# Spreading the inputs over four row groups at once, with the projection in two column groups

**Profile.** The page is one execution under the profiler, slowest core; times in us unless marked ns, Lnnn a source line. Parts: engine busy times, 40 slices in busy tenths (PEclk is TensorE's granted clock), DMA queues, the critical chain, the costliest instruction groups (busy, mean ns, idle before and its releaser), DMA issues. The chain is left out here.

```text
span 4865.4 us, 93550 instructions
## 1 busy us (share of the span) xinstructions
PE 4755.4 (98%) x27759; PEld 2959.0 (61%) x27759; DVE 3632.3 (75%) x4913; ACT 2955.6 (61%) x7734; POOL 3267.7 (67%) x2739
## 2 busy tenths in 40 slices
PE   7999999999999999999999999999999999999999
PEld 4666666666656666666666566666666666666565
DVE  4777777777777777777777777777777777777776
ACT  6665566566656655665666566556665665665565
POOL 5666666666666666666666666666666666666666
PEclk8999999999999999999999999999999999999999
DMA  3112221221221112212211211122122112211221
GB/s 118 65 67 71 75 69 63 82 71 63 71 79 67 67 69 78 69 63 79 72 66 67 81 68 67 67 80 69 63 77 75 65 67 76 73 67 64 82 69 64
DMA packets 192940, 348.00 MB, mean 72 GB/s; under 512 B 33296, under 2 KB 99856, under 8 KB 192800
## 3 DMA queue, kind: packets, MB, share of 16 engines
q1 hardware_dynamic: 192928, 347.86, 20.7%
HBM read 111.01 MB, written 33.82 MB: 30 GB/s over the span
## 5 line engine op out<-in xcount | busy, mean ns | idle before, releaser
L969 DVE CUSTOM_DVE_ANT_0 st<-px,st,lim 128x1024 f32<-128x1024 f32 x2032 | 2635.6, 1339 | 743.9 <-PE px L432 487.4
L786 POOL TENSOR_TENSOR tap<-tap,later 128x512 f32<-128x512 f32 x786 | 1023.3, 1302 | 57.6 <-ACT later L598 16.4
L365 PE MATMUL wb<-xt,win 128*128 128x256 f32 x4192 | 998.3, 387 | 13.1 <-DMA win<-in_w_in 13.1
L446 PE MATMUL py<-st,lhc 128*32 128x512 f32 x8208 | 988.4, 599 | 1.7 <-DVE yt_lo L984 1.6
L365 PEld LDWEIGHTS wb<-xt,win 128*128 128x128 f32 x4192 | 771.2, 191 | 150.1 <-issue 46.7
L432 PE MATMUL px<-stack,cf 32*128 32x512 f32 x4096 | 749.9, 443 | 66.5 <-DVE st L969 47.2
L598 ACT ACTIVATE later<-wb,wc 128x256 f32<-128x256 f32 x1572 | 646.7, 503 | 0.0
L432 PEld LDWEIGHTS px<-stack,cf 32*128 32x128 f32 x4096 | 303.0, 183 | 414.4 <-DVE st L969 246.3
L446 PEld LDWEIGHTS py<-st,lhc 128*32 128x32 f32 x8208 | 214.2, 109 | 498.1 <-issue 492.4
L811 POOL TENSOR_TENSOR xn<-xn,grow 128x1024 f32<-128x1024 f32 x129 | 307.4, 2383 | 294.9 <-ACT xn L625 294.9
L795 POOL TENSOR_TENSOR nmean<-sums 128x1 f32<-128x1 f32 x129 | 24.9, 193 | 710.9 <-ACT xn L614 710.9
(11 more groups left out here) (106 smaller groups left out, 7021.8 us busy)
## 6 DMA issues: line engine op xcount, KB each, us to landing
stack<-xhi SPq DMA_DIRECT2D x1032, 128.0 KB, 2.0
stack<-xn SPq DMA_DIRECT2D x516, 128.0 KB, 2.1
xt<-in_xT SPq DMA_DIRECT2D x66, 512.0 KB, 4.1
res<-in_xtok SPq DMA_DIRECT2D x129, 256.0 KB, 2.6
out<-res SPq DMA_DIRECT2D x129, 256.0 KB, 2.2
sg<-in_xT SPq DMA_DIRECT2D x128, 256.0 KB, 3.0
win<-in_w_in SPq DMA_DIRECT2D x2, 1024.0 KB, 8.8
st<-in_w_out SPq DMA_DIRECT2D x1, 2048.0 KB, 7.8
```

Of the source, the lines that this page charges most:

```text
L365: mm = nc.tensor.matmul(wb[bank][:, part * CH:(part + 1) * CH], win[:, kd, blk * P:(blk + 1) * P], xt[:, kd, :], start=(kd == 0), stop=(kd ...
L446: mm = nc.tensor.matmul(py[g * BSET:(g + 1) * BSET, h * HALF:(h + 1) * HALF], lhc[p][:, g, t, :], state(t, g)[:, h * HALF:(h + 1) * HALF], ...
L786: nc.gpsimd.tensor_tensor(acc, acc, later[q % 2][tap - 1][:, :, :, 0:n].rearrange("p k n x -> p (k n) x"), ALU.add)\
L969: nc.vector._custom_dve(ADD_SAT, out=state(t, g), in0=px[i % 2][:], in1=before, s0=lim[p][:, 0, col:col + 1], s1=lim[p][:, 1, col:col + 1] ...
```

**Timings so far.**

| what | value |
| --- | --- |
| time, median of 3 | 4866.08 us (4864.91 to 4866.89) |
| the profiled execution | 4867.29 us, span 4865.4 us, granted clock 0.995 |
| PE busy | 4755.4 us, 98% |
| PEld (weight loads) busy | 2959.0 us, 61% |
| DVE busy | 3632.3 us, 75% |
| ACT busy | 2955.6 us, 61% |
| POOL busy | 3267.7 us, 67% |
| DMA | 20.7% of the 16 engines' span, 192940 packets, 348.00 MB |

**Computes.**

```python
xr, gate = jnp.split(x @ W_in.T, 2, axis=-1)          # x: (128, 128, 512), W_in: (2048, 512)
xr = xr + t_emb[:, None, :]
xc = silu(depthwise_conv4(xr) + b_conv)               # (128, 128, 1024)
xn = (xc - mean) / sqrt(var + 1e-05) * ln_g + ln_b
Bm, Cm, dt = jnp.split(xn @ W_xproj.T, 3, axis=-1)    # 16 columns each
dt = jnp.tanh(dt @ W_dt.T + b_dt) * 0.01
Ad = 1.0 + dt * (-jnp.tanh(A_log))
Bd = Bm * jnp.minimum(jnp.linalg.norm(xn, axis=-1, keepdims=True), 1.0)
def step(h, inputs):                                  # h: (batch, 16, 1024), 128 steps
    ad, bd, xt, ct = inputs
    h = jnp.clip(h * ad[:, :, None] + bd[:, :, None] * xt[:, None, :], -10.0, 10.0)
    return (h, jnp.einsum('bd,bdh->bh', ct, h))
y = scan(step) + D * xn
out = x + (y * silu(gate)) @ W_out.T
```

**Patch.** A pair's four spread matmuls (two items by two halves of 512 columns) take four different groups of 32 rows; before, both halves of an item used the same rows. For that `stack` holds the halves of a row on different partitions, `wd` holds every coefficient twice, and its transposition goes in two parts, "wt0" and "wt1", with eight transposes in place of four. `cf` has one buffer in place of two. The stacking takes 32 DMAs a tile in place of 12, of the same bytes.

The projection to 48 columns has `xct` as the moving operand, in two column groups that run beside each other, and one more matmul with a doubled identity sums and turns the result. It isn't split around the first input block any more. The squares of the deviations go to `xct`, not to `xhi`; ScalarE makes the high part of U before the tanh. For j = 1 the coefficients are turned ahead of the last output product, as for j = 0.

```diff
 HALVES = {
     0: ["tr0", "xp", "ou", "ga0", "ga1"],
-    1: ["tr1", "xrA", "xrB", "sm", "wt"],
+    1: ["tr1", "xrA", "xrB", "sm", "wt0", "wt1"],
 }
...
+            def high_parts(U, t):
+                for q in range(2):
+                    for h in range(2):
+                        src = xhi[64 * q + t:64 * q + 64:TS, h * HALF:(h + 1) * HALF].bitcast(F32)
+                        sp.dma_start(st32[64 * h:64 * h + 64:2, t, q, :], src.unsqueeze(1).to_broadcast([2 * NB, 2, HALF]))\
+                            .then_inc(stacked[t], 16)
+            def low_parts(U, t, src):
+                for q in range(2):
+                    for h in range(2):
+                        sp.dma_start(st32[64 * h + 1:64 * h + 64:4, t, q, :],
+                                     src[64 * q + t:64 * q + 64:TS, h * HALF:(h + 1) * HALF]).then_inc(stacked[t], 16)
...
-            def project_bcd(half, U, p, j, c):
-                for blk in range(4 * half, 4 * half + 4):
-                    mm = nc.tensor.matmul(wb[bank][:, 0:NPROJ], xct[:, blk, :], wxg[:, blk, :],
-                                          start=(blk == 0), stop=(blk == KI - 1))
+            def project_parts(U, j, c):
+                for i in range(KI // 2):
+                    for g in range(2):
+                        mm = nc.tensor.matmul(wb[bank][HROWS * g:HROWS * (g + 1), 0:P], wxw[:, (2 * i + g) * NPROJ:(2 * i + g) * NPROJ + HROWS], xct[:, 2 * i + g, :],
+                                              start=(i == 0), stop=(i == KI // 2 - 1), tile_position=(0, HROWS * g))
+                mm.then_inc(xp_parts, 1)
+            def project_sum(U, j, c):
+                pe.wait_ge(xp_copied, U + 1)
+                nc.tensor.matmul(wb[bank][:, P:P + NPROJ], xps[:], idn2[:], start=True, stop=True).then_inc(bank_ready[bank], 1)
...
-                for h in range(2):
-                    for i in range(2):
-                        rows = slice(32 * (g0 + i), 32 * (g0 + i) + 32)
-                        mm = nc.tensor.matmul(px[i][:, h * HALF:(h + 1) * HALF], cf[p][rows, t, :],
-                                              stack[rows, t, h * HALF:(h + 1) * HALF], start=True, stop=True,
-                                              tile_position=(32 * (g0 + i), 0))
-                        if h == 1:
-                            mm.then_inc(x_done, 1)
+                for i in range(2):
+                    for h in range(2):
+                        rows = slice(64 * h + 32 * i, 64 * h + 32 * i + 32)
+                        mm = nc.tensor.matmul(px[i][:, h * HALF:(h + 1) * HALF], cf[rows, t, q, :], stack[rows, t, q, :],
+                                              start=True, stop=True, tile_position=(64 * h + 32 * i, 0))
+                    mm.then_inc(x_done, 1)
...
-                        project_bcd(0, U, 1 - j, j, c)
+                        project_parts(U, j, c)
                         input_blocks(f"xrA.{j}", q, 0, f, c)
-                        project_bcd(1, U, 1 - j, j, c)
                         turn_yg(0, T, 1 - j)
                         turn_yg(1, T, 1 - j)
+                        project_sum(U, j, c)
                         input_blocks(f"xrA.{j}", q, 1, f, c)
...
                         project_out(2, T, j, c)
-                        if j == 0:
-                            turn_coefs(U, j, c)
+                        turn_coefs(U, j, c)
                         project_out(3, T, j, c)
-                        if j == 1:
-                            turn_coefs(U, j, c)
...
-                        turn_wd(U, j, c)
+                        turn_wd(0, j, c)
                         gate(1, 1, KD, T, j, c)
+                        turn_wd(1, j, c)
...
             def square_deviations(U, p):
                 act.wait_ge(mean_done, U + 1)
-                for t in range(TS):
-                    act.wait_ge(stacked[t], 48 * U)
-                nc.scalar.activation(xhi[:].bitcast(F32), xn[p][:], ACT.Square, bias=nmean[:], accum_out=ssq[:]).then_inc(ssq_done, 1)
+                act.wait_ge(xp_parts, U + 1)
+                nc.scalar.activation(xct[:].rearrange("p k x -> p (k x)"), xn[p][:], ACT.Square, bias=nmean[:], accum_out=ssq[:]).then_inc(ssq_done, 1)
...
                         square(U, 1 - j)
+                        high_part(U, 1 - j)
                         tanh_dt(U, j, c)
                         expand(U)
                         scale_taps(f"xrB.{j}", q + 1, f, c)
                         copy_out(T, j, j, c)
-                        high_part(U, 1 - j)
                         silu_gate(0, T, j, c)
                         high_coefs(U, j, c)
-                        copy_coefs(U, 1 - j, j, c)
+                        copy_coefs(0, U, j, c)
                         if j == 0:
                             silu_tile(0, f, 0, c)
                         silu_gate(1, T, j, c)
+                        copy_coefs(1, U, j, c)
...
                             if m == 1:
-                                projections(U, j, c)
                                 low_yg(0, T)
                                 low_yg(1, T)
+                                projections(U, j, c)
```

More of the change, by code:

```diff
@@ L47 @@
 PAIRS = ITEMS // 2
+HROWS = P // 2
 HALVES = {
     0: ["tr0", "xp", "ou", "ga0", "ga1"],
-    1: ["tr1", "xrA", "xrB", "sm", "wt"],
+    1: ["tr1", "xrA", "xrB", "sm", "wt0", "wt1"],
 }
@@ L55 @@
 BEFORE = {0: ["first0", "first2", "tr0.1", "xp.1", "xrB.1"],
-          1: ["first1", "first3", "tr1.1", "xrA.1", "sm.1", "wt.1"]}
+          1: ["first1", "first3", "tr1.1", "xrA.1", "sm.1", "wt0.1", "wt1.1"]}
 AFTER = {0: ["ou.0"], 1: []}
@@ L90, in build @@
         wo_lo = sb("wo_lo", [P, KI, DM], F32R)
-        wxg = sb("wxg", [P, KI, NPROJ])
+        wxw = sb("wxw", [P, KI * NPROJ + HROWS - NPROJ])
+        wxg = wxw[:, 0:KI * NPROJ].rearrange("p (k x) -> p k x", k=KI)
+        idn2 = sb("idn2", [P, NPROJ])
+        xps = sb("xps", [P, P])
         wc = sb("wc", [P, KI, TAPS])
@@ L120, in build @@
         xhi = sb("xhi", [P, DI], F32R)
-        stack = sb("stack", [P, TS, DI], F32R)
+        stack = sb("stack", [P, TS, 2, HALF], F32R)
         dx = [sb(f"dx{p}", [P, DI]) for p in range(2)]
@@ L140, in build @@
         lim = [sb(f"lim{p}", [P, 2, ITEMS]) for p in range(2)]
-        wd = sb("wd", [P, TS, NG * NB, 4], F32R)
-        cf = [sb(f"cf{p}", [P, TS, P], F32R) for p in range(2)]
+        wd = sb("wd", [P, TS, 2, 2, 2 * NB, 4], F32R)
+        cf = sb("cf", [P, TS, 2, P], F32R)
         lhc = [sb(f"lhc{p}", [P, NG, TS, BSET]) for p in range(2)]
@@ L199, in build @@
         yt_low = sem("yt_low")
+        xp_parts = sem("xp_parts")
+        xp_copied = sem("xp_copied")
         x3_step = sem("x3_step")
@@ L219, in build @@
         STORED0 = 16
+        STACKED = 16 * 8
         def state(t, g):
@@ L252, in build @@
         block = ctx.enter_context(nc.Block())
+        st32 = stack[:].bitcast(F32)
         @block.sync
@@ L265, in load_gate @@
                 sp.dma_start(xg, xT[c][:, :, t * P:(t + 1) * P]).then_inc(xg_loaded, 16)
-            def stack_part(U, t, part, src):
-                st32 = stack[:].bitcast(F32)
-                sp.dma_start(st32[part:P:4, t, :], src[t:P:TS, :]).then_inc(stacked[t], 16)
             def stack_high(U, t):
@@ L275, in stack_high @@
                 apart(sp)
-                for part in (0, 2):
-                    stack_part(U, t, part, xhi[:].bitcast(F32))
+                high_parts(U, t)
+            def high_parts(U, t):
[9 more added lines that the diff above has]
+                                     src[64 * q + t:64 * q + 64:TS, h * HALF:(h + 1) * HALF]).then_inc(stacked[t], 16)
             def stack_first(U, p):
@@ L287, in stack_first @@
                 for t in range(TS - 1):
-                    stack_part(U, t, 1, xn[p])
+                    low_parts(U, t, xn[p])
             def stack_last(U, p):
                 stack_high(U, TS - 1)
-                stack_part(U, TS - 1, 1, xn[p])
+                low_parts(U, TS - 1, xn[p])
             def load_temb(s):
@@ L328, in _ @@
             for t in range(TS):
-                for part in (0, 2):
-                    stack_part(0, t, part, xhi[:].bitcast(F32))
+                high_parts(0, t)
             sp.wait_ge(lo_done, 1)
             for t in range(TS):
-                stack_part(0, t, 1, xn[0])
+                low_parts(0, t, xn[0])
             with sp.Fori(0, SETS) as s:
@@ L378, in turn_xc @@
                 mm.then_inc(bank_ready[bank], 1)
-            def project_bcd(half, U, p, j, c):
+            def project_parts(U, j, c):
                 bank, _ = bank_use(f"xp.{j}", c)
-                if half == 0:
-                    pe.wait_ge(*vacant(f"xp.{j}", c))
-                for blk in range(4 * half, 4 * half + 4):
-                    mm = nc.tensor.matmul(wb[bank][:, 0:NPROJ], xct[:, blk, :], wxg[:, blk, :],
-                                          start=(blk == 0), stop=(blk == KI - 1))
-                if half == 1:
```

(120 more changed lines are left out.)

**After the run.** New time over old: 0.9782, so faster.

The changed kernel takes 4760.19 us, median of 4 runs (4758.07 to 4762.41), beside 4866.49 us for the kernel before in the same session. The ratio is 0.9782, with a 95% interval of 0.9765 to 0.9799: 106 us, or 2.2%, less.

A forecast was written before the change was run, and what follows sets the result against it. TensorE, busy 98% of the span, was taken as the bound; the terms gave about 1.0 us less per tile, 125 us over 128 tiles, and a little more from waits: 4730 us, 8 times in 10 between 4640 and 4830.

The forecast's parts named there:

- 1.7 + 0.2 - 0.5 - 0.15 - 0.3: Per tile in us: shorter spreads, better projection, minus four added transposes, wait for VectorE's wider subtraction, wait for GpSimd's gating.
- waits that would go: In TensorE's queue: a little more gain, from waits that go, on top of 125 us over 128 tiles.
- A spread loses one of two passes: Each spread, 0.67 us in TensorE's queue: four row groups at once leave one pass, 1.7 us less per tile of eight.
- What leaves TensorE's queue comes off the time: Whole kernel: TensorE is busy 98% of the span, so time taken from its queue is saved if other engines follow.
- The gating caps it: Transposes of the gated output: TensorE would come at about 6.8 us and wait for GpSimd until 7.1, losing 0.3 us.
- The projection is 0.2 us better: Projection in column groups: half the passes, twice the loads, plus the summing matmul; taken as 0.2 us better in all.
- Four more transposes cost 0.5 us: Coefficients' transposes: today's four take 0.41 us; four more a tile, with the second switch, add about 0.5 us.
- the wider subtraction 0.15: Coefficients' subtraction on VectorE, right ahead of the transposes: twice the elements, 0.15 us of wait.
- The way to the slower side: If row groups don't run together and 20 more DMAs a tile delay low parts: 4940 us; slower had chance 0.10.

**Why the prediction was right, and where it missed.**

The main cause is the second pass of the spread. With everything else of the change kept and only two row groups used at a time, the kernel took 4870.65 us, beside 4865.85 us for the kernel before and 4760.19 us for the changed one. The pass brings all of the 106 us and the rest of the change sums to nothing. That nothing has parts. Before set beside this run with two row groups, the last stretch of a tile, from its eighth spread to the next tile's first, grew by 0.27 us, 35 us in 128 tiles, which is the price of the four added transposes. In every second tile the stretch from the fifth spread to the seventh fell by 0.43 us, 28 us in all, with the new place of the coefficients, and the stretch from the second to the third, where the new projection stands, fell by 0.06 us on the mean, 8 us.

The forecast was 4730 us, in 4640 to 4830, faster: the direction and the range held. It forecast 136 us, and 106 came. Its sum, 1.7 + 0.2 - 0.5 - 0.15 - 0.3, is 0.95 us a tile, 122 us; the other 14 us stood for waits that would go, and had no term. What the traces show, 0.82 us a tile, lies elsewhere than the sum has it. With 0.21 us of the forecast for each spread, and its other terms at their places, the two compare like this (us a tile):

| stretch between starts of spreads | forecast | measured |
| --- | --- | --- |
| first to third (projection and gating) | 0.32 | 0.29 |
| third to fifth, seventh to eighth | 0.64 | 0.68 |
| fifth to seventh (coefficients, output product's copy) | 0.43 | 0.00 |
| eighth to the next tile's first (transposes) | -0.44 | -0.14 |

Its steps:

- *A spread loses one of two passes, about 0.2 us, and eight a tile give 1.7 us.* The pass was right: a spread held the queue for 0.67 us and holds it for 0.43, and the stretches bound by the loop of update and spread fell from 3.51 or 3.54 to 3.28 or 3.31 us. The four matmuls now start within 0.01 us of each other, where two had started 0.34 us after the others. This is as the Trainium skill has it in "TensorE: Matmul & The Clock Gate", "Part 3: Packing small matmuls — row/col tiling": matmuls of 32 rows on distinct row groups run beside each other. By the trace the four take 0.43 us with the switch, where full-width matmuls of 512 columns start 0.23 us apart, so four in a row would take 0.92. The eightfold price was too high: undoing the pass gave back only 110 us, 0.86 us a tile, where the forecast has 1.7, or 1.4 with its 0.3 for the gating taken off.
- *What leaves TensorE's queue comes off the time, and some waits go besides.* This is the step that failed. Three of the eight places where a spread became shorter had another wait behind them: GpSimd's gating (second to third spread), ScalarE's scaling that frees the coefficients' bank (fifth to sixth, in the j = 1 tiles), and ScalarE's copy of the output product (sixth to seventh). The prediction priced the first alone; behind the other two it forecast 0.43 us a tile and nothing came. The one wait that did go, 47 us of the seventh spread for VectorE, was replaced: TensorE's steady waits rose from 47 us in one row to 140 us in three.
- *The gating caps it, 0.3 us a tile.* Right, and somewhat small: TensorE waits 0.42 us for it, 56.4 us in all. With half of the gating left out the kernel took 4710.11 us, 50 us less, 0.39 us a tile.
- *The projection is 0.2 us better, with half as many passes but twice as many loads.* The loads were misread: both forms load weights 16 times a tile, 128 columns wide before and 64 after. In TensorE's time the new form wins more (1.03 us and a summing matmul of 0.16 us, in place of 1.75 us). In the kernel's time it wins nothing: with the old projection the kernel took 4765.00 us, a ratio to before of 0.9796 beside 0.9782, as what it saves ends in the wait for the gating.
- *Four more transposes cost 0.5 us, the wider subtraction 0.15.* In TensorE's queue this came out: 0.53 us for the second four, and 0.10 us of wait for the subtraction. In the time it didn't: with four transposes in place of eight the kernel took 4714.76 us, 45 us or 0.36 us a tile less, and from before to after the stretch grew by only 0.14 us. Before the change the loop of update and spread left TensorE 0.27 us to spare there (its last gate product started 0.50 us ahead of the spread, where such products start 0.23 us apart), and this hid a part: 0.63 less 0.27 and less the 0.23 of the pass is 0.13 us.
- *The place of the coefficients* had no term. Turned at their old, late place in the j = 1 tiles, the kernel takes 4745.91 us, 14.3 us less than the changed one; the intervals of the two overlap a little, the single runs lie 10.9 us apart at least. The early place frees the seventh spread from a wait of 0.7 us for VectorE, but TensorE waits for ScalarE instead. With two row groups, where TensorE comes there later, the same place was good: the stretch from the fifth to the seventh spread of a j = 1 tile is 9.84 us, beside 10.27 in the kernel before. With four it has turned bad: 10.33 beside 10.08 at the late place.
- *The way to the slower side, 20 more DMAs a tile on SyncE,* didn't come up. No row of TensorE's waits names a stacking DMA.

So the direction came from a mechanism that was right, and the nearness of the size is in part luck: 0.43 us a tile that was forecast behind the fifth and sixth spreads never came, and the added transposes, which cost 0.30 us less than forecast, made up for most of that.

**What to carry to other kernels.**

When a step that recurs many times in a full queue gets shorter, price it place by place: look up what ends last right behind each of its places. The gain counts where that is the engine's own queue, or a loop of engines that runs through the step, as update and spread do here. It doesn't count where it is the work of another engine that doesn't start earlier when the step gets shorter. Here the same 0.23 us of a spread counted in full at four of eight places of a tile, half at one, and at the other three for little or less than nothing. Two gains ahead of one and the same wait count once, and an order of work that was good for the slow form has to be tried again with the fast one: the early place of the coefficients went with 0.43 us less in every second tile with the long spread and cost 0.25 us with the short one. Work that is added to the queue has to be priced in the same way: where a loop left the engine 0.27 us to spare, that much of the added transposes cost nothing.

**What the runs showed of the hardware that wasn't expected.**

SyncE took the same time to issue each stacking DMA, a copy within SBUF, whether it was one of 128 KB or of 32 KB. Before the change three of 128 KB filled 1.82 us of its timeline, 0.61 us each; after it twelve of 32 KB fill 7.49 us, 0.62 us each. The first row is of the kernel before, the others are of the changed one:

```profile
2419.14 1.82 SPq L270 DMA_DIRECT2D stack<-xn  x3
2402.55 7.49 SPq L294 DMA_DIRECT2D stack<-xn  x12
2416.42 0.34 SPq L318 DMA_DIRECT2D te<-in_temb  x1
2417.64 0.33 SPq L322 DMA_DIRECT2D res<-in_xtok  x1
```

It isn't one time for every DMA: the last two rows are loads from an input, of 128 and 256 KB, and take 0.34 and 0.33 us. What sets the difference no run shows. The stacking DMAs of 32 KB land in 1.8 us by the median, those of 128 KB in 2.1. Splitting costs SyncE's time, 32 DMAs a tile being about 20 us of its 36, and more packets, 283756 in place of 192940; in the changed kernel no engine's wait names a stacking DMA.
